# Preparation of the first two batches moved, third score banks in batch 0, feed-forward units kept for the end

## The diff under test

1. Batch 0's preparation (layers 1 and 2, and the norm of layer 3 up to its bias) runs in `first_prep`, in the slots of the last batch of `layer0`; its tile `x_next` is now shared by both stages, and the second stage starts with it in place.
2. Batch 1's preparation up to its mean runs between the first projections (`HEAD`), and the rest of it early in step 0.
3. Until the end of step 0, the two feed-forward banks serve as third banks of the two score rings (`ring_uses`).
4. In the last step four feed-forward units (20 to 23) are held back and run inside `last_boundary`.
5. The loops over batches 1 to 6 are unrolled, the norm of batch 1 in `layer0` comes earlier (slots 5 and 7), and in step 0 the row maxima are turned two slots later.

Cut to its core:

```diff
+NORM_FIRST, NORM_REST = (5, 7), (11, 13)
@@ layer0, sync
+                    else:
+                        sp.wait_ge(h0_ready, C * NB)
+                        sp.dma_start(x_next[:], dram["y"][0]).then_inc(first_in, 16)
...
+                        sp.dma_start(hy_out[:].rearrange("p i b m -> p (i b) m"),
+                                     dram["hyper_out"][:, :, :, 0, :].rearrange("a i p m -> p (a i) m"))\
+                            .then_inc(first_raw_in, 16)
                     for g in batch_chunks(b):
                         stream(g + RING)
+                    if last:
+                        sp.wait_ge(first_x3, C)
+                        sp.dma_start(dram["x3"][0], x_next[:]).then_inc(first_stored, 16)
@@ layer0, tensor
+                def first_prep(j):
+
+                    if j == 3:
+                        pe.wait_ge(first_in, 16)
+                        pe.wait_ge(first_wb, 1)
+                        pe.wait_ge(hy_copied, 4 * NB)
+                        for c in range(C):
+                            mm = nc.tensor.matmul(ps_hy[:, 0, :], first_wbs[:, c * P:(c + 1) * P], x_next[:, c, :],
+                                                  start=(c == 0), stop=(c == C - 1))
+                        mm.then_inc(first_mm, 1)
+                    if j in (4, 5):
+                        pe.wait_ge(first_relu, 1)
+                        for c in (2 * j - 8, 2 * j - 7):
+                            if c >= 2:
+                                pe.wait_ge(first_read, c - 1)
+                            nc.tensor.matmul(ps_hy[:, 1 - c % 2, :], first_wbs[:, D + c * P:D + (c + 1) * P], rstd[:],
+                                             start=True, stop=True).then_inc(first_mm, 1)
+                    if j == 7:
...
+                        nc.tensor.matmul(ps_hy[:, 1, :], t["ones"][:], sumsq[:], start=True, stop=True)\
+                            .then_inc(first_mm, 1)
+                    if j in (10, 14):
+                        k = (j - 10) // 4
+                        pe.wait_ge(first_total, 2 + k)
...
+                    if j in (11, 15):
+                        k = (j - 11) // 4
+                        pe.wait_ge(first_inv, k + 1)
...
@@ layer0, scalar
+                def first_prep(j):
+                    if j == 3:
+                        act.wait_ge(first_mm, 1)
+                        nc.scalar.activation(rstd[:], ps_hy[:, 0, :], ACT.Relu, bias=t["bd"][:]).then_inc(first_relu, 1)
...
+                    if j in (8, 9, 12, 13):
...
+                        nc.scalar.activation(tmp[:], x_next[:, 2 * half:2 * half + 2, :], ACT.Square)\
+                            .then_inc(first_square, 1)
+                    if j in (10, 14):
+                        k = (j - 10) // 4
+                        act.wait_ge(first_mm, FIRST_SUM[1] + 2 * k)
+                        nc.scalar.activation(root0_col[:], ps_hy[:, 0, 0:4], ACT.Sqrt,
+                                             bias=t["eps5" if k == 0 else "eps6"][:], scale=1.0 / D).then_inc(first_root, 1)
@@ layer0, vector
                 for g in range(4):
                     quantise(NB - 1, g)
+                first_scale(1)
                 for c in range(C):
                     y_chunk(NB - 1, c, ps_u[:, c, :])
@@ tables of layers123
+ALONE_PREP_AT = [None] * (MEAN_STEP + 1) + [3, 6, 16, 19]
+ALONE_SUM_AT = [None, None, 12]
+ALONE_SQUARE_AT = [None, 9]
+ALONE_HIGH_AT = 26
+HEAD = [("q", (0, 1, 2, 3)), ("prep", (0,)), ("k", (0, 1)), ("prep", (1, 2)), ("k", (2, 3)), ("prep", (3, 4)),
+        ("v", (0, 1)), ("prep", (5,)), ("v", (2, 3))]
+HELD = 4
+LAST_O = 22
-def ffn_end(tau):
-    return FFN_FIRST + (FFN_MM - FFN_FIRST) * (tau + 1) // (2 * NSLOT)
+def ffn_end(tau, last=False):
+
+    end = FFN_MM - (HELD * UNIT_MM if last else 0)
+    return FFN_FIRST + (end - FFN_FIRST) * (tau + 1) // (2 * NSLOT)
+def row_slot(b, gp):
+
+    return 16 * gp + (18 if b == 0 else 16)
+def ring_uses():
+
+
+    head = [("s" if i == "prep" or g < 2 else "t", (i, g)) for i, gs in HEAD for g in gs]
+    parts = [(None, head, 3)]
+    for b in range(NB):
+        parts += [(b, step_order(b), 3 if b == 0 else 2), (b, boundary_order(b), 2)]
...
-        banks = {"s": ps_s, "t": ps_t}
+        banks = {"s": [ps_s[:, 0, :], ps_s[:, 1, :], ps_f[:, 0, :]], "t": [ps_t[:, 0, :], ps_t[:, 1, :], ps_f[:, 1, :]]}
@@ layers123, sync
-                sp.dma_start(xa[:], dram["y"][0]).then_inc(x1_in, 16)
-                sp.dma_start(raw[:], dram["hyper_out"][:, :, :, 0, :].rearrange("a i p m -> p (a i) m"))\
-                    .then_inc(raw_in, 16)
-                for i, name in enumerate("qk"):
-                    for half in range(2):
-                        load(None, 2 * i + half, attn_src(name, half))
-                store_residual(0)
+                load(None, 0, attn_src("q", 0))
+                load(None, 1, attn_src("q", 1))
+                load_next(1)
+                load(None, 2, attn_src("k", 0))
+                load(None, 3, attn_src("k", 1))
...
                 load_residual(0)
-                load_next(1)
                 store_residual(1)
@@ layers123, tensor
+                    if b == 1:
+                        for ring in "st":
+                            pe.wait_ge(emptied[ring][2], RING_TOTAL[ring, 2])
...
+                def last_boundary(b):
+
+                    def held(k):
+                        ffn(b, b - 1, k * UNIT_MM, (k + 1) * UNIT_MM)
+
+                    held(20)
+                    turn(b, GROUPS - 1, True)
+                    held(21)
+                    for key in ("turn_hi", "turn_lo"):
+                        wait_emptied(pe, b, (key, GROUPS - 1))
+                    project(b, "o", LAST_O, True)
+                    held(22)
+                    sum_squares(b)
+                    held(23)
 
                 pe.wait_ge(presets, 2)
-                for k in range(PREP_STEPS):
-                    prep(None, 0, k)
-                pe.wait_ge(a_done, 1)
-                for i, name in enumerate("qkv"):
-                    project(None, name, 2 * i)
+                for name, groups in HEAD:
+                    if name == "prep":
+                        for k in groups:
+                            prep(0, 1, k)
+                    else:
+                        project(None, name, 2 * "qkv".index(name), groups=groups)
                 pe.wait_ge(pattern_step, 1 + HG)
                 step(0, False)
-                boundary(0, 0, False)
-                with pe.Fori(1, NB - 1) as b:
+                boundary(0, 0)
+                for b in range(1, NB - 1):
                     step(b, False)
-                    boundary(b, UNITS, False)
+                    boundary(b, UNITS)
                 step(NB - 1, True)
-                boundary(NB - 1, UNITS, True)
+                last_boundary(NB - 1)
                 ffn(NB, NB - 1, 0, FFN_MM)
@@ layers123, scalar and vector, ahead of the projections
+                def first_high(c):
+                    nc.scalar.activation(a_hi[:, c, :], sq[:, c, :], ACT.Identity,
+                                         bias=t["cn"][:, CN_AB, c, 0:1]).then_inc(first_hi, 1)
...
+                    nc.vector.scalar_tensor_tensor(out=a_lo[:, c, :], in0=sq[:, c, :],
+                                                   scalar=t["cn"][:, CN_AB, c, 0:1], in1=a_hi[:, c, :],
+                                                   op0=ALU.add, op1=ALU.subtract).then_inc(first_lo, 1)
```

More of the change, by code:

```diff
@@ L461, in batch @@
                                     hyper(g)
+                            if last and j < NJ - 1:
+                                first_prep(j)
                             if j in DOWN_SLOTS:
                                 down(b - 1, DOWN_SLOTS.index(j))
-                        if j == 13 and not last:
+                        if j == norm_at(b)[1] and not last:
                             sum_squares(b + 1)
@@ L593, in batch @@
                                 chunk_high(g)
-                        if j == 11 and not last:
+                            if last:
+                                first_prep(j)
+                        if j == norm_at(b)[0] and not last:
                             squares(b + 1)
-                        if j == 13 and not last:
+                        if j == norm_at(b)[1] and not last:
                             root(b + 1)
@@ L801, in batch @@
                             track_max(b, MAX_GROUPS.index(j) - 1)
-                        if j == 11 and not last:
+                        if j == norm_at(b)[0] and not last:
                             add_squares(b + 1)
-                        if j == 13 and not first and not last:
+                        if j == norm_at(b)[1] and not last:
                             normalise(b + 1)
@@ L889, with events_in @@
 EVENT_ENDS = event_ends()
-def events_in(tau):
+def events_in(tau, last=False):
     if tau < -1 or tau >= 2 * NSLOT:
         return []
```

(159 more changed lines are left out.)

362 lines of the change are left out of this document (227 added, 135 removed).

## The computation

```python
# layer 0, per batch: conditioned norm, gated up projection, ternary down projection
h = x * ((cond @ norm_w.T + 1.0) * rsqrt(mean(x*x) + 1e-6))
val, gate = split(h @ up_w.T)
y = act_quant(val * gelu(gate)) @ weight_quant(down_w).T + x
# layer 1: adapter whose weights depend on cond (a hypernetwork)
Wd_b = Wd + 0.1 * (cond @ Wdd.T + bdd);  Wu_b = Wu + 0.1 * (cond @ Wdu.T + bdu)
x1 = y + relu(y @ Wd_b.T + bd) @ Wu_b.T + bu
# layer 2: layernorm with conditioned bias
out = (x1 - mean) * rsqrt(var + 1e-5) * weight + bias + tanh(cond @ lin_w.T + lin_b)
x3 = out * weight + bias
# layer 3: attention with 16 heads, then a gated feed-forward
a  = gamma * rmsnorm(x3) + beta
x4 = x3 + a_alpha * attention(a, W_q, W_k, W_v, W_o)
return x4 + f_alpha * swiglu(f_gamma * rmsnorm(x4) + f_beta, gate_w, hidden_w, out_w, out_b)
```

## The kernel as it stood

| | before |
|---|---|
| median of 3 runs | 3016.38 us (3014.59 to 3022.22) |
| profiled execution: its own time / its span | 3018.7 us / 3016.7 us |
| TensorE (PE) busy | 2753.9 us, 91% |
| VectorE (DVE) busy | 1901.4 us, 63% |
| ScalarE (ACT) busy | 1335.8 us, 44% |
| GpSimd (POOL) busy | 670.4 us, 22% |

### Profiler output for the unedited kernel

How to read it: one execution, slowest core, us unless ns; L and a number is a source line. 1 busy time by engine, 2 the same in 40 slices (tenths; PEclk the granted TensorE clock), 3 DMA queues, 4 the chain that set the end, 5 groups by cost and what they waited for, 6 DMA issues and landing times. The chain is left out here.

```text
span 3016.7 us, 46898 instructions
## 1 busy us (share of the span) xinstructions
PE 2753.9 (91%) x17909; PEld 1344.7 (45%) x17938; DVE 1901.4 (63%) x2575; ACT 1335.8 (44%) x1804; POOL 670.4 (22%) x323
## 2 busy tenths in 40 slices
PE   8799999999984566999999999999999999999989
PEld 4344454454432223444444444444444544444434
DVE  4778778778764255567467477467476566656542
ACT  3333333333321147267357447436536626626621
POOL 0400000000000046044035125215305404504400
PEclk9999999999997766999999999999999999999999
DMA  5544444445662400522622532442342262252222
GB/s 189 182 144 168 148 136 164 154 133 187 232 178 91 132 15 1 154 78 64 169 75 73 145 101 71 121 131 71 104 144 69 85 168 71 71 161 71 85 77 91
DMA packets 181618, 354.68 MB, mean 118 GB/s; under 512 B 46592, under 2 KB 104064, under 8 KB 175104
## 3 DMA queue, kind: packets, MB, share of 16 engines
q1 hardware_dynamic: 181376, 351.41, 37.4%
HBM read 280.05 MB, written 54.53 MB: 111 GB/s over the span
## 5 line engine op out<-in xcount | busy, mean ns | idle before, releaser
L1280 POOL TENSOR_TENSOR split_p<-prob,split_p 128x1024 f16<-128x1024 f32 x256 | 548.4, 2145 | 645.9 <-ACT split_p L1549 645.5
L1379 PE MATMUL ps_f<-f_hi,wring 128*128 128x512 f16 x2048 | 667.7, 382 | 17.4 <-DVE f_lo L1841 10.5
L1757 DVE TENSOR_REDUCE q_max<-ps_s 128x1 f32<-128x512 f32 x512 | 348.8, 685 | 114.0 <-PE ps_s L1387 112.2
L1540 ACT ACTIVATE prob<-ps_t 128x512 f32<-128x512 f32 x512 | 299.4, 592 | 266.0 <-PE ps_t L1403 235.9
L446 PE MATMUL ps_u<-h_hi,up_hi 128*128 128x512 f16 x1024 | 389.7, 381 | 25.6 <-DVE h_lo L635 21.2
L1379 PE MATMUL ps_f<-f_lo,wring 128*128 128x512 f16 x1024 | 391.3, 382 | 0.0
L448 PE MATMUL ps_u<-h_hi,up_lo 128*128 128x512 f16 x1024 | 389.8, 381 | 0.0
L447 PE MATMUL ps_u<-h_lo,up_hi 128*128 128x512 f16 x1024 | 389.7, 381 | 0.0
L1379 PEld LDWEIGHTS ps_f<-f_hi,wring 128*128 128x128 f16 x2048 | 200.4, 98 | 266.1 <-issue 27.9
L1379 PE MATMUL ps_f<-g_hi,wring 128*128 128x512 f16 x1024 | 311.3, 378 | 0.0
L581 ACT ACTIVATE gelu<-ps_u 128x512 f32<-128x512 f32 x128 | 76.2, 596 | 483.1 <-PE ps_u L448 483.0
(11 more groups left out here) (212 smaller groups left out, 4384.1 us busy)
## 6 DMA issues: line engine op xcount, KB each, us to landing
ring<-in_hyper SPq DMA_DIRECT2D x128, 512.0 KB, 4.3
wring<-split_gh SPq DMA_DIRECT2D x128, 512.0 KB, 3.3
wring<-split_attn SPq DMA_DIRECT2D x64, 512.0 KB, 4.3
wring<-split_out SPq DMA_DIRECT2D x64, 512.0 KB, 3.8
qs<-split_p SPq DMA_DIRECT2D x96, 128.0 KB, 4.4
ks<-split_p SPq DMA_DIRECT2D x96, 128.0 KB, 4.9
x_next<-in_x SPq DMA_DIRECT2D x8, 1024.0 KB, 6.9
ring<-in_up SPq DMA_DIRECT2D x16, 512.0 KB, 4.5
```

The lines of the kernel that those rows point to most:

```text
L1280: nc.gpsimd.tensor_tensor(p_lo[:, h % 2, two, :], prob[:, two, :], p_hi[:, h % 2, two, :], ALU.subtract).then_inc(p_lo_done, 1)
L1379: mm = nc.tensor.matmul(ps_f[:, bank, :], lo if term == 2 else hi, r_lo if term == 1 else r_hi, start=(q == 0), stop=(q == count - 1))
L1540: nc.scalar.activation(prob[:, kb, :], ps, ACT.Exp, scale=SCORE_SCALE)\
L1757: nc.vector.tensor_reduce(q_max[:, gp % 2, qb, r:r + 1], ps, AX.X, ALU.max)\
```

## Expected

Where the change acts, chains of dependent steps, not an engine, were taken to bound the kernel. Entry -25, batch 0's attention -38, end -12 and unrolling -3 sum to -78 of 3016: 2938 us, range 2902 to 2976.

## Measured

The edit saved 3.7% of the run time.

The changed kernel takes 2905.99 us (median, 2904.74 to 2907.06), beside 3019.24 us for the kernel before, four runs of each: a ratio of 0.9626, 95% interval 0.9609 to 0.9643, which is 113 us less. The profiled execution spans 2905.2 us, 111.5 us less than that of before.

The account below looks back on a forecast made before the run.

Parts of the forecast that it names:

- The chain at the entry of the second stage: Entry of the second stage: projections start when their weights land, about where the chain started, taking off some 53 us.
- What the entry gives back: Batch 1's preparation between the projections, about 10 us; batch 0's inside a batch TensorE bounds, 15 to 20; entry net -25.
- The first attention step: Batch 0's attention, without feed-forward work: -18 for batch 1's preparation and about 20 for a third bank, net -38.
- the third banks: Batch 0's attention: a third bank for scores and transposed scores shortens TensorE's 46 us idle by about 20.
- the absence of batch 1's preparation: Batch 0's attention: no 8.25 us stall for batch 1's load, no long 5.73 us matmuls and handoffs in first slots: -18.
- The end: Around the last output projection: four units held back fill waits of 6.6 and 3.7 us, and smaller ones: -12.
- Unrolling: Unrolling the batch loop: -3 us.
- The way to a slower kernel: Preparation handoffs stall TensorE in first stage's last batch; six unrolled batches fetched late, some 15 us each: about 3030; slower 0.04.

## Review

### Why the forecast had the direction right and the gain too small

The forecast was 2938 us, a gain of 78 us, with a range down to 2902; measured were 2906 us and 113 us. The main cause of the measured gain is that two preparations no longer stand in chains that the rest of the work had to wait for. Batch 0's preparation, put back as a chain between the stages, alone costs 44 us (2950.0 us); batch 1's, put back into the first attention step, alone costs 26 us (2931.8 us). The third banks are worth 12 us (2917.6 us without them), the held units 11 us (2917.3 us without, in one run). The rest is the unrolled loop, about 10 us, and the earlier norm in the first stage, about 5 us; these two were read from traces and not undone alone. The six make some 108 of 113 us. Of the 35 us by which the gain was forecast too small, about 13 lie at the entry, 8 in the unrolled loop, 6 in the first attention step and 5 in the earlier norm.

- **The chain at the entry of the second stage** was forecast to go nearly whole, 53 us, since the projections could start when their weights land. That step was right: from the first stage's last store to the first projection it went from 65.9 to 9.5 us, and the projection now waits for its weights.
- **What the entry gives back** was mis-sized: 25 to 30 us forecast (15 to 20 in the last batch of the first stage, about 10 between the projections), 18.2 us measured. Batch 0's preparation costs the first stage 14.1 us. Batch 1's lengthens the stretch from first projection to first score by 4.1 us (36.9 without it, 41.1 with it): TensorE's busy time there grows by 7.2 us (33.2 to 40.4), and 3.1 us of that fill an idle time before the first score (3.7 us without the preparation, 0.6 with it). The forecast took its price from rows of the old chain, where TensorE was busy 19.4 of 65.9 us, the granted clock was 0.58, near the lower of its two levels (1.2 of 2.4 GHz), and the longest group of matmuls took 5.50 us; between the projections, where TensorE is busy 40.4 of 41.1 us, the granted clock is 0.96 and the same group took 3.60 us.
- **The first attention step** was forecast at -38 us and measured at -43.8 (161.5 to 117.7 us from first score to the boundary's first projection). The sum was close in part by luck: its two terms missed by 10 and 14 us in opposite directions. The forecast gave 20 us to the third banks, from TensorE's 46 us of idle time; they are worth 9.9. It gave 18 us to the absence of batch 1's preparation, counted from the load wait of 8.25 us and the long matmuls of the first slots; that is worth 32.1. With two banks and the preparation moved, the part with the exponentials took 91.5 us, with three and the preparation in it 108.1, with both changes 86.6, with neither 114.5. The failing inference was to read TensorE's idle time as a shortage of banks. With the preparation in this part, the exponentials waited 13.2 us for TensorE's transposed scores and 8.5 us for GpSimd, both of which had the preparation in their queues; without it they waited 4.8 and 1.9 us. ScalarE, the busiest engine of this part, also had some 9 us of the preparation's own work. A run with only the norms put back there showed the limit of that argument: the exponentials' part grew by 16.1 us, but the part before it shrank by 9.5, so the norms' place was worth 6.6 us. The load, the adapter and the mean, which no longer stand among the first scores, were worth 25.5 by difference.
- **The end**, where four feed-forward units held back fill TensorE's waits around the last output projection, was forecast at -12 us and measured at -11.2 in the trace (328.4 to 317.1 us from the start of the last step); without held units the stretch is back at 328.4 us, with the waits of 6.6 and 3.7 us.
- **Unrolling** was forecast at -3 us. Batches 1 to 6 lost 11.0 us, 9.6 of them at their boundaries (266.1 to 256.5 us over the six). This term was off by the largest factor.
- **The earlier norm of batch 1** in the first stage had no term. The wait for it at the start of that batch fell from 15.96 to 9.92 us, and with the preparation out of the first stage this stage ended 5.4 us earlier than before.
- **The way to a slower kernel**, stalls at each handoff in the first stage and late instructions in the unrolled batches, did not come: TensorE's idle time in the last batch of the first stage, up to its last matmul there, is 15.8 us (15.6 before), though the preparation brings one new wait of 5.9 us, and the unrolled batches got shorter.

What stays open: the two-slot delay of the row maxima was in every run, so it was not separated. The 1.8 us of the first attention step that neither banks nor preparation account for bound it only together with what the two share. How much of the banks' 9.9 us came with TensorE's granted clock (0.64 with two banks and 0.76 with three, in the part with the exponentials) is open too.

### What to carry to other kernels

An idle engine in a woven stretch is not by itself a shortage of buffers: list what else stands in the queues of the engines it waits for, and price taking that away before pricing another bank. A dependent chain that runs alone between two stages can be spread over the slots of a busy batch for little more than the price of its matmuls (here the stage grew by 14 us and TensorE's work in that batch by 11, for 56 us off the gap). When work is moved, cost the place it goes to as well: the two norms cost 16.1 us among the exponentials and 9.5 us in the scores-only part to which they were moved, so their move gained 6.6 us.

### What the hardware showed that was not expected

At four of the five returns of the loop over batches 1 to 6, TensorE stood idle for 1.3 to 1.9 us; at the other one its wait of 2.4 us is put down to VectorE. Timeline of the kernel before, at two of the four:

```profile
1729.41 0.38 PE L1328 MATMUL ps_t<-wring,a_lo 128*128 128x512 f16 x1
1731.08 0.39 PE L1379 MATMUL ps_f<-f_hi,wring 128*128 128x512 f16 x1 [1.29 <-issue]
...
2447.22 0.39 PE L1379 MATMUL ps_f<-f_hi,wring 128*128 128x512 f16 x1 [1.57 <-issue]
```

The same place in the unrolled kernel, with no gap:

```profile
1401.45 0.38 PE L1531 MATMUL ps_t<-wring,a_lo 128*128 128x512 f16 x1
1401.66 0.38 PE L1582 MATMUL ps_f<-f_hi,wring 128*128 128x512 f16 x1
1401.88 0.38 PE L1582 MATMUL ps_f<-f_lo,wring 128*128 128x512 f16 x1
```

At these four returns the engine waits for nothing that the profile shows. The five boundaries that a loop return follows took 44.2 to 45.3 us, and the loop's last one, followed by none, 42.75, which is also what they take when unrolled. The Trainium skill, "Runtime: NRT & Kernel Launch", section "Instruction fetch mechanics", says that a taken branch to code outside the fetched pages has to load it before execution goes on, and that straight code is fetched ahead. The traces agree, with 1.3 to 1.9 us at a return and none in the straight code at the same place; that it was the fetch itself, no run here shows.

Switches of ScalarE between square roots and exponentials are part of what the norms cost among the exponentials. ScalarE's table loads in that part of step 0 of the kernel before: line, busy us, mean ns.

```profile
L1513 ACT ACT_TABLE_LOAD x2 | 2.6, 1283 | 0.0
L1540 ACT ACT_TABLE_LOAD x2 | 2.6, 1283 | 0.0
```

The two norms bring four loads of 1283 ns, 5.1 us of ScalarE's time. The changed kernel has one load left in that part (1.3 us), so three loads, 3.8 us, are part of the 9.5 us that ScalarE no longer spends there.
